# Attention scores in two float32r parts, two heads per pass in the row halves of TensorE

### What does this kernel compute?

```python
qh = (layernorm(x) @ Wq.T + bq)      # 2048 x 256 -> 16 heads x 16
kh = (ctx @ Wk.T + bk)               # 1601 x 256
vh = (ctx @ Wv.T + bv)
attn = softmax(einsum('bhqd,bhkd->bhqk', qh, kh) * 16 ** -0.5, axis=-1)
out  = einsum('bhqk,bhkd->bhqd', attn, vh)
x = x + tanh(g_xattn[0]) * (out @ Wo.T + bo)
x = x + tanh(g_ffn[0]) * ffn(layernorm(x))   # 8 experts, top 2, and a shared expert
```

### What does the change do?

Queries and keys are split into two parts of float32r, not three of bfloat16. The part products hi*hi, hi*lo and lo*hi fill 48 rows, and with the two rows for the maximum a head needs 50, so the operands of two heads stand in partitions 0 to 49 and 64 to 113. Scores are made for a pair of heads by two matmuls in a row, into two PSUM banks. VectorE takes the maxima of both banks in one instruction. The maxima go into the query operand by two small GpSimd operations, a 32x32 block transpose on VectorE and eight DMAs, in place of matmuls with the identity and ScalarE copies. Pass A now runs 12 fills ahead of a step's start; the prologue does 44 two-bank fills. V is read where it lies, and the loops over steps are unrolled. The keys get one doubled row, 1602 in all. The core of the diff:

```diff
-SPLIT = 6 * D
-ROWS = SPLIT + 2
+PARTS = 3 * D
+ROWS = PARTS + 2
...
-FILLS = QT * HG * KC + HG
+FILLS = 2 * QT * KC
+NFILLS = STEPS * FILLS
+LEAD = 12
+TURN = 3
+Q_PARTS = ["hi", "hi", "lo"]
+K_PARTS = ["hi", "lo", "hi"]
-A_SHARE = [6, 6, 5, 6, 6, 5, 6, 6, 5, 6, 5, 5, 1]
+A_SHARE = [3, 2, 3, 2, 3, 2, 3, 2, 3, 2, 3, 2, 2]
...
+        def keys(s, p, i, k0, n, rows=ROWS):
+            return k_stack[64 * i:64 * i + rows, s // NC % 2, p, k0:k0 + n]
+        def queries(s, p, i, q0, n, rows=ROWS):
+            return q_stack[64 * i:64 * i + rows, s % NC, p, q0:q0 + n]
+        def fill_at(a):
+            s, r = a // FILLS, a % FILLS
+            return s, r // (QT * KC), r // KC % QT, r % KC
+        def b_bank(e):
+            return ps_b[:, e % 3, :]
...
+            def stage_shift(s, p):
+                sp.wait_ge(shift_turned, 2 * s + p + 1)
+                for i in range(2):
+                    rows = slice(64 * i + PARTS, 64 * i + ROWS)
+                    dst = q_stack[rows, s % NC, p, :].bitcast(F32).rearrange("r (t b x) -> r t b x", t=QT, b=P // 32)
+                    for b in range(P // 32):
+                        at_ = 32 * b + 2 * QT * i
+                        sp.dma_start(dst[:, :, b, :], shift_t[p][at_:at_ + 2 * QT, :]).then_inc(shift_staged[p], 16)
...
+            def turn_shift(s, p):
+                dve.wait_ge(shift_low, 2 * s + p + 1)
+                wait(dve, shift_staged[p], 8 * 16 * s)
+                nc.vector.transpose(shift_t[p][:, :], shift[p][:, :]).then_inc(shift_turned, 1)
+            def maximum(a):
+                s, p, t, j = fill_at(a)
+                dve.wait_ge(a_filled, a + 1)
+                banks = ps_a[:, 2 * (a % 2):2 * (a % 2) + 2, 0:KPW[j]]
+                nc.vector.reduce_max(piece_max[:, p, :, t, j], banks, axis=AX.X).then_inc(a_reduced, 1)
...
+                if a >= FILLS // 2 and a % (FILLS // 2) == TURN:
+                    turn_shift(*divmod(a // (FILLS // 2) - 1, 2))
...
+            def fill_a(a):
+                s, p, t, j = fill_at(a)
...
+                wait(pe, a_reduced, a - 1)
+                for i in range(2):
+                    last = mm(ps_a[:, 2 * (a % 2) + i, 0:KPW[j]], queries(s, p, i, t * P, P, PARTS),
+                              keys(s, p, i, KP0[j], KPW[j], PARTS), start=True, stop=True)
+                last.then_inc(a_filled, 1)
+            def scores(s, k, p):
+                e = EXPS * s + HG * k + 2 * p
+                wait(pe, exp_done, e - 1)
+                if k == 0:
+                    pe.wait_ge(shift_staged[p], 8 * 16 * (s + 1))
+                w = min(P, NKP - P * k)
+                for i in range(2):
+                    mm(b_bank(e + i)[0:w, :], keys(s, p, i, k * P, w), queries(s, p, i, 0, QC),
+                       start=True, stop=True).then_inc(b_filled, 1)
...
+            def step(s):
+                a = FILLS * (s + 1) + LEAD
+                last = s == STEPS - 1
                 for k in range(KT):
+                    n = min(A_SHARE[k], max(NFILLS - a, 0))
+                    scores(s, k, 0)
+                    if n:
+                        fill_a(a)
...
+                    scores(s, k, 1)
+                    for f in range(1, n):
+                        fill_a(a + f)
+                    if k:
+                        probs_times_v(s, k - 1)
+                    elif s:
+                        probs_times_v(s - 1, KT - 1)
...
+                    a += n
```

More of the change, by code:

```diff
@@ L48 @@
 KC = 4
-KP0 = [401 * j - max(0, j - 1) for j in range(KC)]
-KPW = [401] + [400] * (KC - 1)
-SPLIT = 6 * D
-ROWS = SPLIT + 2
+NKP = NK + 1
+KP0 = [400 * j for j in range(KC)]
+KPW = [400] * (KC - 1) + [NKP - 400 * (KC - 1)]
+PARTS = 3 * D
+ROWS = PARTS + 2
 VW = 32
@@ L59 @@
 ROUTE_W = 2 * (E + 2)
-FILLS = QT * HG * KC + HG
 EXPS = KT * HG
[L64 to L81, removed]
-A_SHARE = [6, 6, 5, 6, 6, 5, 6, 6, 5, 6, 5, 5, 1]
-assert sum(A_SHARE) == FILLS == len(A_FILLS)
-SHIFT_AT = [A_FILLS.index(("shift", h, 0)) for h in range(HG)]
+FILLS = 2 * QT * KC
[5 more added lines that the diff above has]
+A_SHARE = [3, 2, 3, 2, 3, 2, 3, 2, 3, 2, 3, 2, 2]
+assert sum(A_SHARE) == FILLS
 V_EARLY = 8
-ONES_EARLY = 6
-LATER = ([("v", k) for k in range(V_EARLY, KT)]
-         + [(kind, 2 * c + a) for c in range(1, NC) for kind in "xq" for a in range(2)]
+LATER = ([(kind, 2 + a) for kind in "xq" for a in range(2)]
+         + [("v", k) for k in range(V_EARLY, KT)]
+         + [(kind, 2 * c + a) for c in range(2, NC) for kind in "xq" for a in range(2)]
          + [("k", KC + j) for j in range(KC)])
-LN_AT = {10: ("norm", 2), 20: ("stats", 3), 30: ("norm", 3)}
+LN_AT = {2: ("norm", 2), 6: ("stats", 3), 10: ("norm", 3)}
 COST = {"v": 2, "x": 2, "q": 4, "k": 3}
+FIRST_K, LAST_K = ("k", KC - 1), ("k", 2 * KC - 1)
 def projection_order():
@@ L109, in projection_order @@
     out += [("p", what) for what in (("k", 0), ("x", 0), ("x", 1), ("k", 1), ("q", 0), ("q", 1), ("k", 2), ("k", 3))]
-    out += [("split", ("k", KC - 1)), ("mid", ("k", KC - 1)), ("split", ("q", 1)), ("stats", 1), ("stats", 2), ("norm", 1)]
+    out += [("split", FIRST_K), ("split", ("q", 1)), ("stats", 1), ("stats", 2), ("norm", 1)]
     out += [("p", ("v", k)) for k in range(V_EARLY)]
-    later, due, spent = list(LATER), [], 0
-    for f in range(FILLS):
+    later, spent, total = list(LATER), 0, sum(COST[k] for k, _ in LATER)
+    for f in range(FILLS + LEAD):
         if f in LN_AT:
             out.append(LN_AT[f])
-        kind, u, j = A_FILLS[f]
-        if later and (kind == "shift" or len(later) > 1 and spent * FILLS <= f * sum(COST[k] for k, _ in LATER)):
+        while later and spent * FILLS <= f * total:
             what = later.pop(0)
@@ L121, in projection_order @@
             out.append(("p", what))
-            if what[0] == "q" and what[1] % 2:
+            if what[0] == "q" and what[1] % 2 or what == LAST_K:
                 out.append(("split", what))
-                due.append((f + 8, what))
         out.append(("a", f))
[L126 to L130, removed]
+    assert not later
     return out
@@ L262, in flamingo_block @@
         rstd1 = sb("rstd1", [P, 16])
-        piece_max = sb("piece_max", [P, HG * QT, KC])
-        neg_max = sb("neg_max", [P, HG * QT])
-        shift = sb("shift_parts", [P, HG * QT, 2], BF16)
+        piece_max = sb("piece_max", [P, 2, 2, QT, KC])
+        neg_max = sb("neg_max", [P, 2, 2 * QT])
+        shift = [sb(f"shift_parts{p}", [P, 32]) for p in range(2)]
+        shift_t = [sb(f"shift_turned{p}", [P, 32]) for p in range(2)]
         rden = sb("rden", [P, QT, H])
@@ L323, in flamingo_block @@
         d_filled, combined, stored = sem("d_filled"), sem("combined"), [sem(f"stored{t}") for t in range(QT)]
[L326 to L332, removed]
-        def out_at(s):
[L335 to L347, removed]
+        def keys(s, p, i, k0, n, rows=ROWS):
[5 more added lines that the diff above has]
+            return s, r // (QT * KC), r // KC % QT, r % KC
+        def out_at(s):
+            return big[:, s * QC:(s + 1) * QC]
+        def b_bank(e):
+            return ps_b[:, e % 3, :]
         def consumer(what):
@@ L357, in parts_of @@
             if kind == "q":
[L358 to L367, removed]
+                cols = slice(n // 2 * QC, (n // 2 + 1) * QC)
+                return q_hi[:, :, cols], q_lo[:, :, cols]
+            return k_hi[:, n // KC, :], k_lo[:, n // KC, :]
         block = ctx.enter_context(nc.Block())
@@ L390, in _, with stage_k @@
                 sp.dma_start(x_in[:, QT * c:QT * (c + 1), :], x_chunks[c]).then_inc(x_loaded[c], 16)
-            def stage_k(g, parts=(0, 1, 2)):
-                if parts[0] == 0:
-                    wait(sp, k_staged, 6 * 16 * g)
+            def stage_k(g, parts=("hi", "lo")):
                 for part in parts:
[L399 to L404, removed]
@@ L406, in stage_q @@
-            def stage_q(s, parts=(0, 1, 2)):
+                    if part == "hi":
+                        wait(sp, k_staged[g % 2], 3 * 2 * 16 * (g // 2))
+                        sp.wait_ge(*((k_copied, 2 * KC) if g > 1 else (k_high, KC)))
+                        sp.wait_ge(key_ones, 2 * (g % 2) + 2)
+                    else:
+                        sp.wait_ge(k_split[g // 2], KC if g < 2 else 1)
+                    src = (k_hi if part == "hi" else k_lo)[64 * (g % 2):64 * (g % 2) + 64, g // 2, :]
@@ L408, in stage_q @@
+                    for r in range(3):
+                        for i in range(2):
+                            if K_PARTS[r] == part:
+                                dst = k_stack[64 * i + D * r:64 * i + D * (r + 1), g % 2, :, :].bitcast(F32)
+                                sp.dma_start(dst, src[32 * i:32 * i + 32, :]).then_inc(k_staged[g % 2], 16)
+            def stage_q(s, parts=("hi", "lo")):
                 g, c = s // NC, s % NC
-                if parts[0] == 0:
-                    wait(sp, q_staged[s % 2], 6 * 16 * (s // 2))
@@ L411, in stage_q @@
```

(154 more changed lines are left out.)

197 lines of the change are left out of this document (58 added, 139 removed).

### Where does the old version spend its time?

One profiled execution on the slowest core, in us unless ns is written; L12 is line 12 of the kernel. 1 busy time (PEld: TensorE's weight loads), 2 busy tenths in 40 slices (PEclk: granted clock), 3 DMA queues, 4 the chain that ended last, 5 costly groups with the idle time before them and its releaser, 6 DMA issues.

```text
span 972.3 us, 19994 instructions
## 1 busy us (share of the span) xinstructions
PE 921.5 (95%) x5332; PEld 445.8 (46%) x5332; DVE 736.3 (76%) x1561; ACT 591.0 (61%) x1113; POOL 179.7 (18%) x266
## 2 busy tenths in 40 slices
PE   5678999999999999999999999999879999999998
PEld 3433333333333333333333333333336888888887
DVE  5788878878879887797887887988754657666564
ACT  2236777777777777777777777777654242332422
POOL 6635100000000000000000000000652232332232
PEclk9789999999999999999999999999989999999999
DMA  5626010110401101041011032020010020100000
GB/s 192 84 87 84 1 53 1 53 49 3 97 5 51 51 0 51 22 80 51 0 51 47 5 126 120 35 83 16 1 66 0 1 77 12 66 22 0 12 12 22
DMA packets 24643, 43.46 MB, mean 45 GB/s; under 512 B 3744, under 2 KB 17312, under 8 KB 24608
## 3 DMA queue, kind: packets, MB, share of 16 engines
q1 hardware_dynamic: 24608, 43.02, 15.7%
HBM read 11.88 MB, written 2.10 MB: 14 GB/s over the span
## 4 chain that ended last, share of the span: by engine, by line
PE 84%; DVE 8%; issue 3%; ACT 2%; POOL 1%; DMA 1%; DVEq 0%; SPq 0%; POOLq 0%; ACTq 0%
PE ps_b L1097 21%; PE ps_o L1080 20%; PE ps_a L1060 17%; PE ps_a L1197 12%; PE ps_b L1217 6%; PE ps_a L1065 2%; ACT probs L710 1%; DVE xn L873 1%; DVE x_in L786 1%; DVE piece_max L819 1%; PE ps_o L1039 1%; DVE dw_hi L850 1%; DMA q_stack<-q_part 1%; PE ps_b L1039 1%; PE ps_b L1011 1%
## 5 line engine op out<-in xcount | busy, mean ns | idle before, releaser
L819 DVE TENSOR_REDUCE piece_max<-ps_a 128x1 f32<-128x400 f32 (+1 forms) x1024 | 520.1, 567 | 107.2 <-PE ps_a L1060 101.8
L710 ACT ACTIVATE probs<-ps_b 128x512 f32<-128x512 f32 (+1 forms) x832 | 435.7, 602 | 141.5 <-PE ps_b L1097 138.8
L1097 PE MATMUL ps_b<-q_stack,k_stack 98*128 (+2 forms) x832 | 312.6, 385 | 3.8 <-ACT probs L710 1.6
L1060 PE MATMUL ps_a<-k_stack,q_stack 96*128 (+2 forms) x1024 | 292.1, 336 | 14.1 <-DMA q_stack<-q_part 8.5
L1080 PE MATMUL ps_o<-probs,v_group 128*32 128x512 f32 (+1 forms) x1664 | 222.5, 607 | 0.7 <-ACT probs L710 0.7
L1097 PEld LDWEIGHTS ps_b<-q_stack,k_stack 98*128 (+2 forms) x832 | 80.2, 98 | 272.0 <-issue 203.2
L1060 PEld LDWEIGHTS ps_a<-k_stack,q_stack 96*128 (+1 forms) x1024 | 99.7, 98 | 90.6 <-DVE piece_max L819 15.9
L531 POOL CAST shift_parts<-neg_max 128x4 bf16<-128x4 f32 x64 | 12.1, 188 | 562.8 <-DVE neg_max L824 562.5
L602 POOL TENSOR_TENSOR hidden_lo<-hidden,hidden_hi 128x512 fp32r<-128x512 f32 x48 | 61.9, 1289 | 171.1 <-ACT hidden_hi L738 171.1
L747 ACT ACTIVATE silu<-ps_a 128x512 f32<-128x512 f32 x48 | 28.7, 598 | 93.7 <-PE ps_a L1197 93.7
L921 DVE TENSOR_TENSOR hidden<-silu,ps_a 128x512 f32<-128x512 f32 x48 | 33.0, 687 | 61.8 <-ACT silu L747 60.6
(11 more groups left out here) (178 smaller groups left out, 874.0 us busy)
## 6 DMA issues: line engine op xcount, KB each, us to landing
v_group<-v_all SPq DMA_DIRECT2D x16, 832.0 KB, 4.1
q_stack<-q_part SPq DMA_DIRECT2D x96, 64.0 KB, 2.8
k_stack<-k_part SPq DMA_DIRECT2D x24, 200.1 KB, 6.5
outT<-attention_out SPq DMA_DIRECT2D x4, 1024.0 KB, 6.4
x_in<-in_x SPq DMA_DIRECT2D x4, 512.0 KB, 8.9
gu<-in_gu SPq DMA_DIRECT2D x2, 1024.0 KB, 7.7
x_again<-in_x SPq DMA_DIRECT2D x4, 512.0 KB, 3.8
result<-res SPq DMA_DIRECT2D x16, 128.0 KB, 1.7
```

What stands on the lines that cost most here:

```text
L710: nc.scalar.activation(probs[0:KW[k], (k + par) % 2, h, :], ps_b[0:KW[k], b_bank(i, par), :], ACT.Exp, scale=SCALE).then_inc(exp_done, 1)
L819: nc.vector.reduce_max(piece_max[:, u, j:j + 1], ps_a[:, f % 4, 0:KPW[j]], axis=AX.X).then_inc(a_reduced, 1)
L1060: mm(ps_a[:, f % 4, 0:KPW[j]], queries(s, h, t * P, P, 0, SPLIT), keys(s, h, KP0[j], KPW[j], SPLIT), start=True, stop=True).then_inc(a_fil ...
L1097: mm(ps_b[0:KW[k], b_bank(i, par), :], keys(s, h, k * P, KW[k]), queries(s, h, 0, QC), start=True, stop=True).then_inc(b_filled, 1)
```

### How long did it take before?

| | before |
|---|---|
| time, median of 3 runs | 976.14 us (975.73 to 977.83) |
| profiled execution: span | 972.3 us |
| PE busy | 921.5 us (95%) |
| DVE busy | 736.3 us (76%) |
| ACT busy | 591.0 us (61%) |
| POOL busy | 179.7 us (18%) |
| chain that ended last, by engine | PE 84%, DVE 8%, issue 3%, ACT 2% |
| chain, pass B matmuls L1097 / V matmuls L1080 / pass A matmuls L1060 | 21% / 20% / 17% |

### What was predicted before the run?

TensorE bounded attention before; afterwards a loop of about 2.65 us per tile would, 34.5 us a step. Saving some 4.5 us in 15 to 16 steps, about 70 us, gives 976 - 70 = about 906 us, 8 in 10 between 862 and 965.

### Faster or slower?

Run time went up by 4.2%.

The change made the kernel slower: 1015.5 us (median of 5 runs, 1015.39 to 1023.81) beside 976.06 us before, a ratio of 1.0418 with a 95% interval of 1.0384 to 1.0453. The profiled execution was the longest of the five, with a span of 1021.7 us beside 972.3, so the difference of the spans, 49.4 us, overstates the loss by some 10 us.

What follows compares the result with a forecast made beforehand.

Steps and rivals of the forecast that it cites:

- the sum: Whole kernel: 15 to 16 attention steps, each some 4.5 us shorter, save about 70 us from 976, giving about 906 us.
- the loop per tile: Attention, each key tile: exponential, pair and fills, V matmuls, next pair's latency and signals, about 2.65 us; thirteen make 34.5 us.
- the exponential with its signal: Attention loop per tile: one exponential taken as 0.52 us, with signals counted only in the loop's total of about 2.65 us.
- pair and fills: Attention loop per tile: the score pair and its fills on TensorE, taken together as 0.6 us.
- the V matmuls: Attention loop per tile: the matmuls with V keep their 1.0 us on TensorE.
- the next pair to its exponential: Attention loop per tile: latency of the next score pair, taken as 0.4 to 0.5 us.
- Float32r cost TensorE nothing by itself: TensorE matmuls: float32r adds no time, since 512 columns pass in 0.23 us from start to start.
- the two row halves: Attention score matmuls: if a pair runs side by side, each score pair or fill takes about 0.25 us or less.
- The two-bank maximum: VectorE in attention: 800 columns take about 0.92 us, and 32 of them 29.5 us a step, not a new bound.
- The prologue: Before attention: loses a part product's work, gains 12 two-bank fills, 11 us of VectorE, of which 0 to 5 us count.
- The strongest way to the other side: Attention: halves don't overlap, a tile takes about 3.2 us, a step 42, the kernel near 1,020 us; slower overall given 0.16.

### Why was the prediction wrong?

The forecast was 906 us, faster with a chance of 0.82; the kernel took 1015.5 us, 4.2% slower than before.

**The main cause of the slowdown is TensorE's clock.** An attention step is one of 16 rounds; 14 of them lie between the first and the fifteenth attention output. Before, the granted clock was 1.00 in all 14, with TensorE busy 198.7 of 200 us. After the change TensorE waited in every tile (one of the 13 key tiles of a step), 0.5 to 0.6 us for an exponential, and was busy 3.0 to 3.5 of every 4 us. In 12 of the 14 steps, nearly always at their start, the clock then fell to 0.5, the lower of its two levels, 1.2 GHz, for 7 us in most of them and for 27 in one. Steps with the full clock took 38.4 us, less than the 39.45 before; steps with a fall took 41 to 48. At full clock the 14 steps would have taken 538 us, 14 less than before; they took 582, so the falls cost 44 us of the profiled execution.

A run shows the cost too. With some pass A fills (a fill is one pair of the score matmuls that serve the row maxima) made three times over, in a slot where TensorE waited, the clock stayed at 1.00 in all 14 steps, a step took 38.4 us, and the kernel took 983.5 us, 32 us less than the change, for more work. The 14 steps took 536 us in its profile and 582 us in that of the change. That the short waits bring the clock down is the likely reason, but this run alone does not prove it (see what stays open). The Trainium skill, page "TensorE: Matmul & The Clock Gate", section "A second HAM failure mode: psum-queue depth-cycling" (HAM is the chip's activity monitor), tells of a kernel in which TensorE idles briefly and often between groups of matmuls and the clock goes back and forth between its two levels; the trace agrees that the clock drops again and again, here with no idle time of TensorE longer than 0.7 us in the 14 steps.

**The step that failed first: the sum took every matmul at full clock.** It priced TensorE's spare time at nothing, where the runs showed falls worth 44 us. No term and no rival asked whether an engine that goes from 99% busy to waiting in each tile keeps its clock.

**The second failure was a size: the loop per tile.** The prediction did see that with three PSUM banks and pairs of scores a loop would run through one exponential, a pair and fills, the V matmuls and the next pair, and gave it 2.65 us, or 34.5 us a step. It measured 2.80 us with two fills and 3.15 with three, 38.4 us a step. The terms: the exponential with its signal 0.65 us (0.52 was the spacing of exponentials in a row, but the pair waits for one to end: 0.59, and a signal on top); pair and fills 0.62 with two fills but 0.97 with three (0.6 was taken for both); the V matmuls 0.99 (1.0); the next pair to its exponential 0.53 (0.4 to 0.5). In a step that is 0.15 us for each of 13 tiles and 0.35 us more for the six with three fills, 2.0 and 2.1 us, together about the 3.9 us by which a step was off. Over 16 steps the 3.9 us are 62 us, most of the gain that was expected. So the loop is the larger part of the 109 us between forecast and measurement, and the falls are most of the rest. Without the falls the kernel would have ended between about 962 us (an estimate: 976 less those 14 us) and the 983.5 us of the run that held the clock, not near 906.

What makes up those 3.9 us was tested in part. A tile's third fill waits for VectorE's 0.99 us maximum, and its place is worth 1.1 us of a step: with only that fill moved behind the V matmuls, a step took 37.35 us and the kernel 982.5 us. Pairs taking two of three banks cost 0.2 us in a tile of two fills (2.60 us with single-bank waits), but with both undone a step still took 37.04 us and the kernel 971.7 us, 0.6% less than before: fills and maxima then met in other places. Moving the V matmuls between the pairs changed nothing (38.42 us a step). So the waits between engines held the step and not the load of one: in the changed kernel's step at full clock TensorE and VectorE were each busy 31.8 of 38.4 us, ScalarE 28.7. What keeps the step 2.5 us over the forecast with both undone was not tested.

**What held.** Float32r cost TensorE nothing by itself, and the two row halves ran side by side: two matmuls of 400 columns in 0.34 us, what one took before. The Trainium skill, page "TensorEngine Tiling (Array Packing)", section "Tiling Modes", says that tiles can execute in parallel; the trace agrees with this 0.34 us. The two-bank maximum took 0.99 us, 0.90 from start to start in a row, against an estimate of 0.92. The prologue grew by 7.3 us to the first exponential, against 0 to 5 counted.

**The strongest way to the other side named the right time for the wrong reason.** It had the two row halves not overlapping, a kernel at 1,020 us. They overlapped; the clock and the longer loop brought the time there, so that number was luck.

What stays open: why the fall comes at the start of a step, and what makes the clock fall in one kernel and not in another. Moving only the third fill left TensorE no busier (29.6 of 36 us at full clock, beside 30.7 of 37), yet the clock fell in 2 of 14 steps and not 12. With scores waiting for single banks TensorE was busier, 33.8 of 38.6 us, and it fell in 7. With the V matmuls moved, at much the same load and waits (32.5 of 38.4 us), it fell in 3 in the profiled execution. So neither TensorE's load nor the length of its waits tells by itself whether the clock falls. The last step, 8 us longer than before, ran mostly at half clock, and most of it has no fills left to fill its waits; that is read from the trace, not tested.

### What carries over to other kernels?

When a change takes work off the engine that was always busy, ask what the next loop through the waits is, and price it by lengths from start to end plus a signal, not by spacings in a full pipeline. If that engine is TensorE, also ask whether it will now wait in every tile; a kernel whose step is 1 us shorter at full clock came out 4.2% slower here through the clock, and repeating a matmul in the wait is a quick test of that. An operand layout that takes PSUM banks two at a time also ties the engines closer together: with three banks, waits for single ones took 0.2 us off a tile of two fills here.

### What did the runs show of the hardware?

- TensorE's clock fell to half in 12 of 14 steps with no idle time of TensorE longer than 0.7 us in them and TensorE busy 83% of the time at full clock (30.7 of 37 us); more matmuls in the waits, of no use to the result, took 32 us off a kernel of 1015 us.
- The load at full clock did not order the kernels by their falls: 2 of 14 steps at 30.9 us busy of 37.4, 7 at 33.8 of 38.6, 3 at 33.8 of 37.0.
- The falls vary in length: steps of one kernel took 41.0 to 48.0 us, and with the V matmuls moved executions of one kernel spread from 1002 us (mean clock 0.929) to 1031 us (0.890).
- Two float32r matmuls of 50 rows and 512 columns in the two row halves took 0.50 us together, where one of 98 bfloat16 rows took 0.39.
